# Local attention in an eight-stage kernel: split weights with two buffers, made a third per period; 1/length in GpSimd steps; new orders and PSUM banks

## What was changed

- The upper and lower parts of `Wqkv` get two buffers. In each of the last three periods of a layer ScalarE makes one third of the next layer's upper part, and VectorE makes the lower third one period on. GpSimd no longer splits.
- 1/length: VectorE bounds the squared length and makes a first guess by integer arithmetic on the float's bits; GpSimd refines it in two rounds of four small dependent operations on 128x32 elements. The square root on ScalarE and the reciprocal on VectorE go. Constants of the rounds are folded into the rotary tables.
- TensorE's order in a period, its waits and the PSUM banks are new: values share banks 0 and 1 with keys, scores and gate/up have 2 and 3, the turned queries 6 and 7. The queries' turn and the turn of the normed rows move to the start of the next period.
- On VectorE the sums of the probabilities move to the next period; on GpSimd the second rotated sum does.
- Single instead of double buffers for `qT`, `pr`, `pT` and `aoT`. The weights of `l0attn`, `l1attn` and `l2attn` get tiles of their stages, and are loaded once the last projection of the stage before is through; the loads of `Wqkv` are issued at other items.

The core of the diff, without the shapes and the indices that follow from it:

```diff
+ROOT_SEED = float(0x5F1FFFF9)
+ROOT_FIRST = 0.703952253
+ROOT_STEPS = (2.38924456, 3.0 / ROOT_FIRST ** 2)
+ROOT_FACTOR = ROOT_FIRST ** 3 / 2 * (1 + 3.2e-7)
...
-for _l in range(1, DEPTH0):
-    LOADS["l0ffn"][NT * _l - 3] = ((f"l0ffn_qkv_{_l}", f"l0ffn_split_{_l - 1}"),)
 for _l in range(2, DEPTH0):
-    LOADS["l0ffn"][NT * _l - 1] = ((f"l0ffn_rest_{_l}", f"l0ffn_{_l - 2}"),)
+    LOADS["l0ffn"][NT * _l - 5] = ((f"l0ffn_qkv_{_l}", f"l0ffn_split_{_l - 1}"),)
+for _l in range(2, DEPTH0):
+    LOADS["l0ffn"][NT * _l - 1] = ((f"l0ffn_rest_{_l}", f"l0ffn_{_l - 2}"), *LOADS["l0ffn"].get(NT * _l - 1, ()))
...
     before = C.ends[name.replace("ffn", "attn")]
     PE, A, V, G = S.PE, S.ACT, S.DVE, S.POOL
     ps = C.ps
+
+    upper, lower = (S.sb(f"wqkv_{n}", [P, 2, 3 * INNER], F32R) for n in ("upper", "lower"))
     base = C.part(name, "tables").rearrange("p (x t e) -> p x t e", x=4, t=NT)
     mask_f = C.part(name, "mask").rearrange("p (a n) -> p a n", a=2)
...
-    Q, K, VALUES, QT, KT, SCORES, PT, O = 6, 0, 4, 0, 2, 6, 4, 4
-    YT, MIX, SHIFTED, HNT, GATE_UP, DOWN = 6, 4, 2, 2, 2, 3
+    Q, K, VALUES, QT, KT, SCORES, PT, O = 6, 0, 0, 6, 2, 2, 4, 4
+    YT, MIX, SHIFTED, HNT, GATE_UP, DOWN = 5, 5, 7, 4, 2, 6
...
-    upper, lower = (S.sb(f"wqkv_{n}", [P, 3 * INNER], F32R) for n in ("upper", "lower"))
...
-        def lower_part(l, x):
-            eng.wait_ge(*A.at(l, "upper", x))
-            nc.gpsimd.tensor_tensor(lower[:, thirds(x)], layers[l]["wqkv"][:, thirds(x)],
-                                    upper[:, thirds(x)].bitcast(F32), ALU.subtract).then_inc(*G(l, "split", x))
...
             v = heads(rq[:, i % 2, x])
+            eng.wait_ge(*G.at(i, "rn", 1))
             eng.wait_ge(*G.at(i, "rot", x))
-            eng.wait_ge(*V.at(i, "rn"))
             nc.gpsimd.tensor_tensor(v, v, rn[:, i % 2, x].unsqueeze(2).to_broadcast([P, H, E]),
                                     ALU.mult).then_inc(*G(i, "unit", x))
 
+        def over_length(i):
+            x, y = n2[:, i % 2], rn[:, i % 2]
+            eng.wait_ge(*V.at(i, "seed"))
+            for k, c in enumerate(ROOT_STEPS):
+                nc.gpsimd.tensor_tensor(rt[:, :, :], y, y, ALU.mult).then_inc(*G(i, "y2", k))
+                eng.wait_ge(*G.last())
+                nc.gpsimd.tensor_tensor(rt[:, :, :], rt[:, :, :], x, ALU.mult).then_inc(*G(i, "xy2", k))
+                eng.wait_ge(*G.last())
+                nc.gpsimd.tensor_scalar(rt[:, :, :], rt[:, :, :], c, None, ALU.subtract).then_inc(*G(i, "step", k))
+                eng.wait_ge(*G.last())
+                nc.gpsimd.tensor_tensor(y, rt[:, :, :], y, ALU.mult).then_inc(*G(i, "rn", k))
...
         for p in range(ITEMS + 3):
+            if exists(p - 1):
+                rotated(p - 1, 1)
             if exists(p - 2):
                 probs(p - 2)
             if exists(p - 1):
                 unit(p - 1, 1)
             if exists(p + 1):
                 tables(p + 1)
-            if ends(p):
-                lower_part((p + 1) // NT, 0)
             if exists(p):
                 rotated(p, 0)
-            if ends(p):
-                lower_part((p + 1) // NT, 1)
-            if ends(p - 1):
-                lower_part(p // NT, 2)
-            if exists(p):
+                over_length(p)
                 unit(p, 0)
             if exists(p - 2):
                 over_deviation(p - 2)
-            if exists(p):
-                rotated(p, 1)
...
         def upper_part(l, x):
             eng.wait_ge(*loaded(f"qkv_{l}"))
-            if l >= 1:
-                eng.wait_ge(*PE.at(NT * l - 1, "qkv", x))
-            nc.scalar.activation(upper[:, thirds(x)], layers[l]["wqkv"][:, thirds(x)], ACT.Copy).then_inc(*A(l, "upper", x))
+            nc.scalar.activation(upper[:, l % 2, thirds(x)], layers[l]["wqkv"][:, thirds(x)], ACT.Copy).then_inc(*A(l, "upper", x))
...
-        def root(i):
-            eng.wait_ge(*V.at(i, "n2_bound"))
-            nc.scalar.activation(length[:, i % 2], n2[:, i % 2], ACT.Sqrt).then_inc(*A(i, "length"))
...
         for p in range(ITEMS + 3):
+            if exists(p):
+                keep_input(p)
             if exists(p - 3):
                 keep_normed(p - 3)
-            if exists(p):
-                keep_input(p)
             if exists(p - 1):
                 keep_queries(p - 1)
             if exists(p - 3):
...
                 square(p, 0)
             if exists(p - 2):
                 keep_probs(p - 2)
-            if ends(p):
-                upper_part((p + 1) // NT, 0)
             if exists(p):
                 square(p, 1)
             if exists(p - 1):
                 keep_keys(p - 1)
-            if ends(p - 1):
-                upper_part(p // NT, 2)
-            if exists(p):
-                root(p)
+            if p % NT > 0 and p // NT + 1 < DEPTH:
+                upper_part(p // NT + 1, p % NT - 1)
             if exists(p - 2):
                 keep_out(p - 2)
-            if ends(p):
-                upper_part((p + 1) // NT, 1)
             if exists(p - 1):
...
+        def lower_part(l, x):
+            eng.wait_ge(*A.at(l, "upper", x))
+            nc.vector.tensor_tensor(lower[:, l % 2, thirds(x)], layers[l]["wqkv"][:, thirds(x)],
+                                    upper[:, l % 2, thirds(x)].bitcast(F32), ALU.subtract).then_inc(*V(l, "split", x))
...
-        def bound(i):
+        def seed(i):
             eng.wait_ge(*V.at(i, "n2", 1))
-            nc.vector.tensor_scalar(n2[:, i % 2], n2[:, i % 2], 1e-24, None, ALU.max).then_inc(*V(i, "n2_bound"))
-
-        def over_length(i):
-            eng.wait_ge(*A.at(i, "length"))
+            nc.vector.tensor_tensor(n2[:, i % 2], n2[:, i % 2], least[:, :, :], ALU.max).then_inc(*V(i, "n2_bound"))
+            eng.wait_ge(*V.last())
             if i >= 2:
                 eng.wait_ge(*G.at(i - 2, "unit", 1))
-            nc.vector.reciprocal(rn[:, i % 2], length[:, i % 2]).then_inc(*V(i, "rn"))
+            nc.vector.tensor_scalar(rn[:, i % 2].bitcast(I32), n2[:, i % 2].bitcast(I32), -0.5, ROOT_SEED,
+                                    ALU.mult, ALU.add).then_inc(*V(i, "seed"))
...
         for p in range(ITEMS + 3):
+            if exists(p - 2):
+                sums(p - 2)
             if exists(p):
                 rest_of_input(p)
+            if p >= 1 and (p - 1) % NT > 0 and (p - 1) // NT + 1 < DEPTH:
+                lower_part((p - 1) // NT + 1, (p - 1) % NT - 1)
             if exists(p - 1):
                 keep_values(p - 1)
             if exists(p - 3):
...
                 sines(p, 0)
                 squared_length(p, 0)
                 squared_length(p, 1)
-                bound(p)
+                seed(p)
                 cosines(p, 1)
-                over_length(p)
             if exists(p - 1):
                 maximum(p - 1)
             if exists(p - 2):
...
                 sines(p, 1)
             if exists(p - 2):
                 moments(p - 2)
-                normalise(p - 2)
             if exists(p - 3):
                 add_mlp(p - 3)
-            if exists(p - 1):
-                sums(p - 1)
+            if exists(p - 2):
+                normalise(p - 2)
...
-                eng.wait_ge(*(G if l else V).at(l, "split", x))
+                eng.wait_ge(*V.at(l, "split", x))
             for hf in range(HALVES):
                 col = x * INNER + hf * 512
-                for k, (part, w) in enumerate(((1, upper), (0, upper), (0, lower))):
...
-                    eng.wait_ge(*A.at(p - 2, "exp"))
-                elif p == 1:
-                    eng.wait_ge(*V.at(0, "sin", 0))
                 turn_input(p)
             if exists(p - 3):
-                if p == 3:
-                    eng.wait_ge(*A.at(1, "kT"))
-                elif p >= ITEMS:
+                turn_normed(p - 3)
+            if exists(p - 1):
+                if p >= ITEMS:
                     eng.wait_ge(*V.at(p - 4, "y"))
+                turn_unit(p - 1, 0)
+            if exists(p - 3):
+                eng.wait_ge(*A.at(min(p - 2, ITEMS - 1), "exp"))
                 gate_and_up(p - 3)
+            if exists(p - 1):
+                eng.wait_ge(*A.at(p - 1, "qT"))
             if exists(p):
                 eng.wait_ge(*V.at(p, "hT"))
                 project(p, 0)
             if exists(p - 2):
-                if p - 1 < ITEMS:
-                    eng.wait_ge(*V.at(p - 1, "values"))
                 turn_probs(p - 2)
             if exists(p):
                 if p >= 1:
-                    eng.wait_ge(*A.at(p - 1, "qT"))
+                    eng.wait_ge(*V.at(p - 1, "values"))
                 project(p, 1)
             if exists(p - 1):
                 if p >= 3:
                     eng.wait_ge(*V.at(p - 3, "hid"))
                 elif p == 2:
-                    eng.wait_ge(*A.at(0, "kT"))
+                    eng.wait_ge(*A.at(0, "exp"))
                 turn_unit(p - 1, 1)
             if exists(p - 2):
                 weigh_values(p - 2)
             if exists(p - 1):
```

(85 more changed lines are left out.)

32 lines of the change are left out of this document (14 added, 18 removed).

## The computation

```python
def attn_layer(x, Wqkv, qs, ksc, Wo):        # 16 heads of 64, window 32 (L1_ffn: 8 heads, window 64)
    q, k, v = split(x @ Wqkv, 3)             # 128 -> 3 x 1024
    q = q / max(norm(q), 1e-12) * qs         # per head
    k = k / max(norm(k), 1e-12) * ksc
    q = q * cos * scale + rotate_half(q) * sin * scale
    k = k * cos / scale + rotate_half(k) * sin / scale
    # each block of `window` queries sees its own and the previous block of keys
    attn = softmax(where(mask, -big, q @ k.T * 8.0))
    return (attn @ v) @ Wo
# one layer: the input has half of its features shifted by one token
x = x + attn_layer(shift_tokens(x), ...)
h = layernorm(shift_tokens(x)) * lg + lb
a, g = split(h @ w1 + b1, 2)
x = x + (a * gelu(g)) @ w2 + b2
```

## Baseline

| what | before |
|---|---|
| time, median of 3 runs (lowest to highest) | 1186.58 us (1181.5 to 1187.8) |
| profiled execution: time, span of the slowest core | 1183.61 us, 1181.8 us |
| spans of the 8 cores | 1159.2 to 1181.8 us |
| busy: TensorE matmul / weight load | 925.5 us (78%) / 740.0 us (63%) |
| busy: VectorE / ScalarE / GpSimd | 769.5 (65%) / 644.4 (55%) / 551.4 us (47%) |
| chain that ended last, by engine | TensorE 54%, VectorE 17%, ScalarE 11%, issue 10%, GpSimd 7% |
| mean granted TensorE clock of the slowest core | 0.872 |

### Its profile

The page is one execution under the profiler, slowest core; times in us unless marked ns, Lnnn a source line. Parts: engine busy times, 40 slices in busy tenths (PEclk is TensorE's granted clock), DMA queues, the critical chain, the costliest instruction groups (busy, mean ns, idle before and its releaser), DMA issues.

```text
span 1181.8 us, 27344 instructions; the slowest of 8 cores (1159.2 to 1181.8 us)
## 1 busy us (share of the span) xinstructions
PE 925.5 (78%) x11447; PEld 740.0 (63%) x11457; DVE 769.5 (65%) x1619; ACT 644.4 (55%) x1438; POOL 551.4 (47%) x406
## 2 busy tenths in 40 slices
PE   6896658988888987978886799588869868878643
PEld 4674446777777866867776566456657646646532
DVE  3665467777767766766772643677734786489866
ACT  2543337977778867867884376278844311121131
POOL 2442165857657747656661154356511525376000
PEclk8998779999889988988998799799988767778975
DMA  7000102120222021111110400100104000000000
GB/s 247 2 1 1 41 20 86 30 77 20 70 73 74 18 90 57 37 70 56 34 39 2 145 1 2 73 19 15 28 20 138 1 0 21 1 1 1 1 1 9
DMA packets 9307, 47.77 MB, mean 40 GB/s; under 512 B 1312, under 2 KB 2336, under 8 KB 6752
## 3 DMA queue, kind: packets, MB, share of 16 engines
q1 hardware_dynamic: 9184, 46.02, 12.1%
HBM read 32.12 MB, written 0.26 MB: 27 GB/s over the span
## 4 chain that ended last, share of the span: by engine, by line
PE 54%; DVE 17%; ACT 11%; issue 10%; POOL 7%; DMA 1%; POOLq 0%; DVEq 0%; SPq 0%; ACTq 0%
PE ps L1080 7%; PE ps L1141 6%; PE ps L1130 3%; PE ps L1087 3%; PE ps L1164 3%; PE ps L1106 3%; PE ps L604 2%; PE ps L1358 2%; PE ps L1173 2%; PE ps L1116 2%; PE ps L211 2%; DVE l0ffn_n L971 2%; POOL l3attn_q_over L409 1%; PE ps L1816 1%; PE ps L1379 1%
## 5 line engine op out<-in xcount | busy, mean ns | idle before, releaser
L783 POOL TENSOR_TENSOR l0ffn_rotated<-l0ffn_rotated,l0ffn_r 128x1024 f32<-128x1024 f32 x48 | 113.3, 2360 | 48.7 <-DVE l0ffn_r L964 48.7
L1080 PE MATMUL ps<-l0ffn_wqkv_upper,l0ffn_hT 128*128 128x512 f32 x288 | 100.0, 429 | 4.2 <-DVE l0ffn_hT L947 4.2
L789 POOL TENSOR_TENSOR l0ffn_rotated<-l0ffn_rotated,l0ffn_rn 128x1024 f32<-128x1024 f32 x48 | 91.5, 1905 | 22.0 <-DVE l0ffn_rn L981 22.0
L870 ACT ACTIVATE l0ffn_pr<-ps,l0ffn_negmax 128x64 f32<-128x64 f32 x384 | 81.3, 361 | 28.4 <-DVE l0ffn_negmax L986 28.4
L1141 PE MATMUL ps<-weights,l0ffn_aoT 128*128 128x128 f32 x384 | 63.1, 331 | 11.6 <-ACT l0ffn_aoT L881 8.4
L1141 PEld LDWEIGHTS ps<-weights,l0ffn_aoT 128*128 128x128 f32 x384 | 57.7, 237 | 14.7 <-ACT l0ffn_aoT L881 10.5
L956 DVE TENSOR_TENSOR l0ffn_rotated<-ps,l0ffn_tables_scaled 128x1024 f32<-128x1024 f32 x48 | 58.4, 1218 | 12.4 <-ACT l0ffn_squares L850 7.0
L1106 PE MATMUL ps<-l0ffn_kT,l0ffn_qT 64*32 64x64 f32 x3072 | 43.6, 241 | 28.4 <-issue 28.4
L288 PE MATMUL ps<-ones,ident 128*128 128x128 f32 x288 | 47.2, 341 | 23.4 <-DVE bn_st L235 23.4
L1106 PEld LDWEIGHTS ps<-l0ffn_kT,l0ffn_qT 64*32 64x32 f32 x3072 | 35.8, 113 | 43.3 <-issue 43.3
L800 POOL TENSOR_TENSOR l0ffn_rstd<-l0ffn_ve,neghalf 128x1 f32<-128x1 f32 x24 | 13.2, 552 | 103.4 <-DVE l0ffn_ve L1012 103.4
(11 more groups left out here) (473 smaller groups left out, 2806.2 us busy)
## 6 DMA issues: line engine op xcount, KB each, us to landing
weights<-in_l0ffn_qkv SPq DMA_DIRECT2D x6, 1536.0 KB, 8.9
l0ffn_values_shifted<-l0ffn_values SPq DMA_DIRECT2D x24, 384.0 KB, 3.5
weights<-in_l0ffn_rest SPq DMA_DIRECT2D x6, 1049.0 KB, 8.0
l0ffn_values_shifted<-l0ffn_values SPq DMA_DIRECT2D x18, 128.0 KB, 3.4
weights<-in_l2ffn SPq DMA_DIRECT2D x1, 2288.0 KB, 10.6
weights<-in_l3attn SPq DMA_DIRECT2D x1, 2209.0 KB, 17.7
weights<-in_l2attn SPq DMA_DIRECT2D x1, 1990.0 KB, 8.3
l1ffn_values_shifted<-l1ffn_values SPq DMA_DIRECT2D x14, 128.0 KB, 2.3
```

What stands on the lines that cost most here:

```text
L783: nc.gpsimd.tensor_tensor(rq[:, i % 2, x], rq[:, i % 2, x], r2[:, x], ALU.add).then_inc(*G(i, "rot", x))
L789: nc.gpsimd.tensor_tensor(v, v, rn[:, i % 2, x].unsqueeze(2).to_broadcast([P, H, E]), ALU.mult).then_inc(*G(i, "unit", x))
L870: last = nc.scalar.activation(pr[:, i % 2, g * SPAN:(g + 1) * SPAN], s[:, g * SPAN:(g + 1) * SPAN], ACT.Exp, bias=nm[:, i % 2, g:g + 1])
L1080: last = nc.tensor.matmul(C.bank((Q, K, VALUES)[x] + hf), hT[:, part, at:at + P], w[:, col:col + 512], start=(k == 0), stop=(k == 2))
```

## Expected

The prediction took a quiet period to be bound by a chain of waits almost wholly on TensorE, 17.2 us. Gains of 24 and about 2 us against 6 us more waiting gave net -20 us: 1166 us, range 1146 to 1193.

## On the chip

Run time went up by 0.79%.

| what | before | after |
|---|---|---|
| time, median of 8 runs each | 1182.41 us | 1191.57 us |
| ratio after / before, 95% interval | | 1.0079, 1.0053 to 1.0105 |
| spans of the 8 cores (profiled execution) | 1159.2 to 1181.8 us | 1169.0 to 1189.7 us |
| busy: VectorE / ScalarE / GpSimd | 769.5 / 644.4 / 551.4 us | 803.8 / 606.6 / 595.0 us |
| six-layer stage, mean of the 8 cores | 510.1 us | 519.2 us |

The account below looks back on a forecast made before the run.

Parts of the forecast that it names:

- the list of what the change adds: Costs on TensorE: its new order adds an estimated 0.2 us more waiting in each of 32 periods, 6 us.
- the slow periods: Three of a layer's four periods, 22.2, 20.5 and 18.7 us, blamed on weight split and ScalarE's copy; the quiet one 17.2.
- The gain term: Local-attention stages: half of a layer's 9.7 us excess over four quiet periods goes, 5 boundaries x 4.9 = 24 us.
- the 26 us of the forecast: Gains in the local-attention stages: 24 us at five layer boundaries and about 2 us in the two-layer stage.
- The term for the new order: TensorE: token shift right behind mixing product, normed rows' turn close behind normalisation; 0.2 us in 32 periods, 6 us.
- The strongest rival: GpSimd: eight small steps at 0.55 us add 4.4 us per period, 32 us or more, about 1200 us; slower 0.17.

## Afterwards

### Why the prediction was wrong

The prediction was 1166 us, a gain of 20 us; the kernel took 1191.6 us, 9 us more than before. That this lies inside the stated range, 1146 to 1193 us, is luck: the slow end of that range was not drawn for what happened.

**The main cause.** In three of a layer's four periods VectorE makes a third of the next layer's lower weights just ahead of its copy of the values out of PSUM. TensorE's keys projection needs those banks. With these two statements swapped, and nothing else, the kernel took 1167.5 us in place of 1191.6; with the third made on GpSimd it took 1156.5 us. So the order of two operations on VectorE cost some 24 us. Without it the change is a gain of 14 us (ratio 0.9881 to the kernel before on the same chip) or, with the split left on GpSimd, of 23 to 26 us (ratio 0.9803; 1156.5 against 1182.4).

**The step that failed: the list of what the change adds.** It priced a later token shift and turn of the normed rows on TensorE (6 us), and feared small steps on GpSimd. It gave the lower third on VectorE no term at all, though each of these, 128x1024 elements, is on VectorE's path through the period. Even at the 1.22 us that it takes alone, 15 of them would have been 18 us of work, a term of the sum; here nearly all took 2.95 us. Their price without the loads was measured with the weight loads cut to 64 columns: 1164.7 us with the thirds on VectorE, 1140.8 us on GpSimd, 24 us. (It is by chance the same as the 24 us of the swap, which were measured with full loads and hold a part that came through them.)

**A second step that failed: what the slow periods were slow for.** The prediction put the slow periods (22.2, 20.5 and 18.7 us against 17.2) down to the split and the copy behind the square root, and called the gaps in TensorE's instructions something that the change does not touch. The kernel before, at those periods (330.9 to 353.1 the first, to 373.6 the second):

```profile
335.05 0.69 SPq L320 DMA_DIRECT2D weights<-in_l0ffn_qkv  x1
...
344.77 1.15 PE L1106 MATMUL ps<-l0ffn_kT,l0ffn_qT 64*32 64x64 f32 x60 [3.68 <-issue]
345.84 3.78 PE L1141 MATMUL ps<-weights,l0ffn_aoT 128*128 128x128 f32 x16
...
360.33 2.37 POOL L772 TENSOR_TENSOR l0ffn_wqkv_lower<-weights,l0ffn_wqkv_upper 128x1024 fp32r<-128x1024 f32 x1 [1.18 <-ACT l0ffn_wqkv_upper L838]
...
367.25 2.36 POOL L772 TENSOR_TENSOR l0ffn_wqkv_lower<-weights,l0ffn_wqkv_upper 128x1024 fp32r<-128x1024 f32 x1 [2.24 <-ACT l0ffn_wqkv_upper L838]
```

The slowest, 22.2 us, holds no part of the split and no wait for the copy. It holds a load of the next `Wqkv`, a gap of 3.68 us in the scores and a mixing product of 3.78 us in place of 2.05, which, less the 0.44 us gap of the quiet period, make up its 5.0 us over that one. And the change does touch this: it moves that load into the period in which the rest of the weights is loaded.

**Why 2.95 us and not 1.22.** The third reads two operands from SBUF, and in one period of the kernel after it starts at 297.50 while GpSimd scales the probabilities, 297.46 to 299.36. It ends at 300.45, 1.09 us after GpSimd did. GpSimd's next operation starts at 299.32, takes 2.88 us where it takes 1.90 elsewhere, and ends 1.75 us after the third. With the copy of the values put between, the third started at 352.50, GpSimd's operation ended at 353.11, and the third took 1.69 us, to 1.08 us behind it. So each engine did nearly its whole operation only once the other's was over. The Trainium skill says this on its page "SBUF — State Buffer", in the section on the two separate sides: a VectorE operation with two SBUF inputs and a GpSimd operation that reads SBUF take a shared pair of ports as an exclusive lock, for the whole instruction; whichever starts first has it, and the other fully blocks. The traces agree, to some 0.15 us, by these numbers.

**The second way of loss: the loads.** The next weights are loaded once the values are copied, so a copy 3 us late moves 2.6 MB of loads from 4.3 us into the period to 7.2 and 8.1 us, where they are in flight while TensorE issues its scores: there one core stood still for 6.18 us, with the DMA engines 93% busy, and its mixing product behind took 3.62 us where it took 2.05 at full clock. The loads cost 29 us before the change and 27 us after it, but 16 us (1156.5 against 1140.8) once the third was on GpSimd. There, in the period that has both loads, the load of the rest went out at 4.4 and that of the projection weights at 8.7 us; with the values copied first they went out at 4.3 and 5.0 us, and the layer's first period took 22.38 and not 20.11 us, which over five layers would be 11 us, about what lies between these two kernels. That spreading the loads is what helps is read from the traces and was not tried by itself.

**The gain term was mis-sized.** The prediction took half of the 9.7 us that a layer's four periods lie over four quiet ones for the bunched split and the square root, 24 us in five layers. With the loads cut, the kernel before took 73.3 us a layer in place of 79.2 in the mean of its cores: three of its four periods fall to 17.7 to 17.9 us, and only the fourth, in which two thirds of the split are made, stays at 20.0. So the split and what stood behind the square root had about 2 us a layer to give, 10 us in all, and the loads were most of the excess. The mixing product's wait for ScalarE's copy did vanish, and the fourth period was 17.8 us where the third was on GpSimd; with the loads cut that kernel leads the kernel before by 11 to 12 us (ratios 0.9660 and 0.9752; 1140.8 against 1152.5). The other 12 to 14 of its 23 to 26 us came from loads that hurt less. That the sum is near the 26 us of the forecast is luck.

**The term for the new order was right in kind.** The forecast had 0.2 us more waiting in each period, 6 us. TensorE waits 0.47 us behind the mixing product for VectorE's addition, and 0.2 us less for the normed rows' ScalarE pass (0.4 us before, 0.2 after). Putting the down product back ahead of the shift gave only 4.6 us (1187.0 against 1191.6), since 5.0 us then came up at VectorE's sines.

**The strongest rival was wrong.** It feared 0.55 us for each of the eight GpSimd steps. They took 0.24 to 0.30 us, 2.6 us in all, and GpSimd still had 0.8 us or more to spare ahead of the power; with 2.38 us more work on GpSimd the kernel was faster. Its 0.55 us was a power on one column, no step of this kind. The time came out on the slow side for another reason.

**What stays open.** After the last item has entered, the six-layer stage takes 64.0 us to drain, 59.7 before, which is 4.3 of the 9.1 us that the stage lost. That was not taken apart. How much of the 24 us is the blocking between the two engines, and how much the thirds would have cost at 1.22 us each, was not measured either. That the scores stand still because instructions come late behind the loads fits the traces (a 16 KB packet on the instruction queue at 304.3 and the next at 312.5, where the same part of the quiet period has them 3.5 and 3.9 us apart; elsewhere in the periods 10 and 12 us pass without such a standstill), and that the loads cause the gaps is shown; the way between is inferred.

### What to carry to other kernels

When work is moved onto an engine, ask first what stands behind it in that engine's order and who waits for that: an eviction that frees a bank comes ahead of work that nobody needs for a period. An operation with two SBUF inputs on VectorE is priced by what GpSimd does at that moment, not by its time alone. And where weights are loaded during the work, a late release also moves the transfer, so look at what it will then meet.

### What was not expected of the hardware

- Loads from memory stop TensorE, though nothing it computes waits for them. With the six-layer stage's loads cut to 64 columns the kernel before took 29 us less and the kernel after 27 us less, and the issue gaps in the scores of the latter fell from 33.3 to 12.9 us.
- A gap of this sort comes with a second cost. The granted clock was 1.00 ahead of it, 0.75 in the 6.2 us of standstill and 0.55 in the 4.2 us behind, so the sixteen matmuls of the mixing product took 3.62 us where they took 2.05.
- A 1.22 us operation of VectorE took 2.95 us beside GpSimd, and made GpSimd's next one 2.88 us long in place of 1.90.
